# Leaving out the filler matmuls at the front of a four-layer graph network

## What was changed

Three `fill` steps of three products each go (two ahead of `turn0.0`, one between it and `m0`), and the 12 products at the start become 11. In records: 36 ahead of `turn0.0` become 22, and 6 behind it become none.

```diff
 ORDER = {
     "tensor": """
-        fill_a.1 fill_b.1 turn0.0 fill_c.1 m0 m1 gather0.0 vecs project0_a.0 project0_b.0 gather0.1 turn0.1 turn0.2
+        turn0.0 m0 m1 gather0.0 vecs project0_a.0 project0_b.0 gather0.1 turn0.1 turn0.2
...
-WARM_UPS = 12
-FILLERS = {"fill_a": 3, "fill_b": 3, "fill_c": 3}
+WARM_UPS = 11
...
             pe.wait_ge(s_consts, ONES)
-            def warm(n):
-                for _ in range(n):
-                    mm(flat(1, B)[:, 0:P], ones[:, :], ones[:, :], start=True, stop=True)
-
-            warm(WARM_UPS)
+            for _ in range(WARM_UPS):
+                mm(flat(1, B)[:, 0:P], ones[:, :], ones[:, :], start=True, stop=True)
 
             for step, g in program("tensor"):
-                if step in FILLERS:
-                    warm(FILLERS[step])
                 if step == "m0":
```

## What the kernel has to compute

```python
def norm(x): return maximum(_layernorm(x), 0)
x = x + L0(norm(x))   # w_i = q_i . sum_j adj_ij k_j / 16, softmax over i, times v
x = x + L1(norm(x))   # adj * exp(q k^T), rows normalised, times v (weights and biases)
x = x + L2(norm(x))   # y = h @ w, scores s_i + s_j through tanh, leaky, exp, times adj
x = x + L3(norm(x))   # two hypergraph convolutions, layer norm between them, + h
```

## Where the time went without the edit

| | |
|---|---|
| time, median of 3 | 106.87 us (106.87 to 107.14) |
| the profiled execution's own time | 107.18 us |
| its span on the slowest core (core 2) | 105.4 us |
| spans of the 8 cores | 103.9 to 105.4 us |
| TensorE busy, core 2 | 98.7 us, 94% of the span |
| share of the chain that ended last | PE 79% (products of ones 7%), ACT 9%, DVE 6% |
| DMA busy, 8 to 20 us, core 2 | 0.94 of its engines, 309 GB/s |
| core 1: last matmul ends, clock after it | 100.23 us; mean granted clock 0.80 in 102 to 104 us |

### Its profile

How to read it: one execution, slowest core, us unless ns; L and a number is a source line. 1 busy time by engine, 2 the same in 40 slices (tenths; PEclk the granted TensorE clock), 3 DMA queues, 4 the chain that set the end, 5 groups by cost and what they waited for, 6 DMA issues and landing times.

```text
span 105.4 us, 2267 instructions; the slowest of 8 cores (103.9 to 105.4 us)
## 1 busy us (share of the span) xinstructions
PE 98.7 (94%) x680; PEld 90.8 (86%) x680; DVE 79.2 (75%) x357; ACT 71.1 (67%) x196; POOL 62.0 (59%) x90
## 2 busy tenths in 40 slices
PE   6999999999999999999999997889999999999950
PEld 6999888988898798999899775679999999999920
DVE  0504869799999998977997898999584627498970
ACT  6113367974879998593564999999989949940000
POOL 4123256452977579994393314397688799897300
PEclk9999999999999999999999999999999999999999
DMA  3989999300000000000000000000000000000055
GB/s 99 267 257 290 319 351 342 129 0 0 3 0 3 0 6 0 3 0 0 0 6 0 0 0 0 0 3 6 0 3 0 0 6 0 0 0 0 0 201 198
DMA packets 3435, 6.57 MB, mean 62 GB/s; under 512 B 352, under 2 KB 1632, under 8 KB 3424
## 3 DMA queue, kind: packets, MB, share of 16 engines
q1 hardware_dynamic: 3424, 6.44, 18.8%
HBM read 5.39 MB, written 1.05 MB: 61 GB/s over the span
## 4 chain that ended last, share of the span: by engine, by line
PE 79%; ACT 9%; DVE 6%; issue 2%; DVEq 0%; POOL 0%; POOLq 0%
PE psum L841 64%; PE psum L898 7%; PE psum L837 7%; DVE XA L621 2%; ACT H L430 2%; ACT tT L437 2%; ACT ea L504 1%; DVE H L616 1%; ACT tT L515 1%; ACT vy L529 1%; DVE vy L785 1%; ACT hT_hi L443 1%; ACT psum L535 0%; ACT ecol L507 0%; DVE hT L606 0%
## 5 line engine op out<-in xcount | busy, mean ns | idle before, releaser
L311 POOL TENSOR_TENSOR rstd<-var,minus_half 128x2 f32<-128x2 f32 x12 | 8.9, 743 | 14.8 <-DVE var L577 8.5
L590 DVE TENSOR_TENSOR hT_lo<-psum,hT_hi 128x512 fp32r<-128x512 f32 x16 | 10.7, 684 | 6.9 <-ACT hT_hi L443 4.8
L443 ACT ACTIVATE hT_hi<-psum 128x512 fp32r<-128x512 f32 x12 | 6.9, 595 | 4.5 <-PE psum L837 4.4
L430 ACT ACTIVATE H<-XB,nmr,rstd 128x256 f32<-128x256 f32 x16 | 8.7, 594 | 1.1 <-DVE nmr L583 1.1
L841 PE MATMUL psum<-pw_lo,hidden_hi 128*128 128x258 f32 x32 | 9.4, 295 | 0.0
L841 PE MATMUL psum<-hT_lo,pw_hi 128*128 128x256 f32 x32 | 9.3, 291 | 0.0
L841 PE MATMUL psum<-pw_hi,hidden_lo 128*128 128x258 f32 x32 | 9.0, 283 | 0.0
L841 PE MATMUL psum<-pw_hi,hidden_hi 128*128 128x258 f32 x32 | 9.0, 282 | 0.0
L898 PE MATMUL psum<-ones 128*128 128x128 f32 x42 | 8.0, 376 | 1.0 <-POOL ones L291 1.0
L841 PE MATMUL psum<-hT_hi,pw_hi 128*128 128x256 f32 x32 | 8.9, 277 | 0.0
L841 PE MATMUL psum<-hT_hi,pw_lo 128*128 128x256 f32 x32 | 8.9, 277 | 0.0
(11 more groups left out here) (167 smaller groups left out, 352.2 us busy)
## 6 DMA issues: line engine op xcount, KB each, us to landing
XA<-in_x_dram SPq DMA_DIRECT2D x4, 256.0 KB, 7.4
raw<-in_w_dram SPq DMA_DIRECT2D x2, 512.0 KB, 10.3
out_dram<-XA SPq DMA_DIRECT2D x3, 256.0 KB, 2.2
raw<-in_wqk_dram SPq DMA_DIRECT2D x1, 524.0 KB, 4.8
raw<-in_wqk_dram SPq DMA_DIRECT2D x1, 513.0 KB, 5.8
adjT<-in_adjT_dram SPq DMA_DIRECT2D x4, 128.0 KB, 7.2
wv<-in_wv_dram SPq DMA_DIRECT2D x2, 256.0 KB, 7.7
adj<-in_adj_dram SPq DMA_DIRECT2D x1, 512.0 KB, 9.5
```

Source lines behind the costliest of these rows:

```text
L311: gp.tensor_tensor(rstd[g][:, :], var[g][:, :], minus_half[:, :], ALU.pow).then_inc(s_rstd[l], 1)
L430: sc.activation(H[g][:, b, :], X[l][g][:, b, :], ACT.Relu, bias=nmr[g][:, b:b + 1], scale=rstd[g][:, b:b + 1]).then_inc(s_h[l], 1)
L443: sc.activation(hT_hi[g][:, :, :, :], quarters(g, A), ACT.Copy).then_inc(s_hi[l], 1)
L590: v.tensor_tensor(hT_lo[g][:, :, :, :].rearrange("p c b n -> p (c b n)"), flat(g, A), hT_hi[g][:, :, :, :].bitcast(F32).rearrange("p c b n ...
```

## Forecast, written ahead of the run

TensorE was taken to bound the kernel, its front chain being the products of ones. The slowest core's gain, 0.6 us or up to 2 less what later x takes back, was put at about 0.8: 106.1 us, range 105.0 to 107.5.

## Measured

The kernel now needs 0.74% less time.

The changed kernel took 106.26 us (median of 13 runs) beside 106.89 us for the kernel before on the same chips: a ratio of 0.9926, 95% interval 0.9912 to 0.9939, so 0.74% or 0.6 to 0.8 us faster. The median's 13 runs hold three of 107.87, 109.55 and 115.33 us, in which one or two cores show a lower mean clock than the others; the ratio leaves them out, and the median of the other ten is 106.11 us.

The account below looks back on a forecast made before the run.

Parts of the forecast that it names:

- What the records cost: At TensorE's front, the 22 records that stay end near 6.0 us; M0 could start near 7.0, 2.1 us sooner than 9.13.
- What it brings in the real kernel: Over all cores, the slowest counts: 0.6 us faster or up to 2, about 0.8 expected; chance of faster 0.62.
- two cases: End of the slowest core: 0.6 us sooner if each execution has one late first-weight transfer, up to 2 us if not.
- the later x: Later transfers of x, with the DMA 0.94 busy to 20 us, take back part of the up to 2 us; no size.
- the late core: Core 6, waiting for the first weights until 8.73 us even with its fillers, keeps its end at 104.8 us.
- Which transfer: Before M0, late first weights hold core 6 until 8.73 us; later x takes back an unsized part of the gain elsewhere.
- The slower side: TensorE idle before M0 on core 6 drops its clock: about 109 us, 108 if it returns midway; chance of slower 0.24.
- The danger named: On core 6, M0 and M1 (3.73 us) at half speed after idling add up to 3.7 us to its 104.8.

## Afterwards

### Why the prediction was right

**What the records cost.** The prediction was that 22 slow records end near 6.0 us, four slow transposes follow to 6.9, and M0 could start 2.1 us sooner than 9.13 us. Right in its size. With M0 and M1 multiplied from constants and the front transfers lightened in both kernels, taking the 20 records out moved the time from 107.04 to 104.69 us, 2.35 us; M0's start on core 2 was 6.68 us, after four transposes of 1.05 us. That is the full price of the fillers on a core that no transfer holds. In the changed kernel itself the transposes of core 2 were already fast, 0.60 us, and M0 started at 6.27 us, 2.86 us sooner instead of 2.1: when the matmuls become fast changes from one execution to the next.

**What it brings in the real kernel.** The forecast was that only the slowest core counts, that one core with a late weight transfer keeps its time, and that about 0.8 us come off, to 106.1 us. Measured: 106.89 to 106.26 us, ratio 0.9926 (0.9912 to 0.9939). That 0.8 came so close is in part luck: it was chosen between two cases, 0.6 us with one such late core and up to 2 us without, less a term for the later x that was given no size. Nor did the late core stay where it was put, at a span of 104.8 us. In the changed kernel's profile the latest first weights held M0 only until 7.55 us instead of 8.73, that core ended at 103.7, and the slowest core of ten executions ended anywhere from 103.9 to 104.9 us. The main cause of the gain is that TensorE's own useless products had held the slowest core of the kernel before; the same constants and lighter transfers with the records still in changed nothing (107.04 us against 106.99 of the kernel before in the same comparison, ratio 1.0006). The main cause of its being 0.7 and not 2.2% is the landing of the front transfers. Without the records, with M0 and M1 freed of the weights and three later transfers of 128 KB gone, the kernel took 105.84 us (ratio 0.9891, 0.9867 to 0.9915); with 768 KB less in the first 1677 KB of the stream as well (x of pair 0 256 KB, two weights 524 and 513, adjT 128, wv0 256) it took 104.69 us (0.9784, 0.9762 to 0.9806). In the profile of the changed kernel the second slowest core waited 1.08 us for the first weights, and ended at 103.7 us, while a core that waited for none of this ended at 102.6.

**Which transfer.** This step was too narrow. It named the first weights as what holds the late core, and the later x as what takes something back. Both waits stand in the profiles, but neither is the floor. With M0 and M1 freed of the weights the kernel took 105.72 us (0.9859 to 0.9925), with the later x brought forward 105.86 (0.9871 to 0.9919), both intervals overlapping that of the changed kernel; with both edits it took 105.84, not the 104.8 to 105.3 that was expected of the two. There the slowest core waited 1.13 us for adjT of pair 0, which landed at 10.3 us. Only with fewer bytes in the queue did adjT come at 7.8 us at the latest, and the rest of the gain appear. All these transfers are issued by one engine, one behind the other; freeing TensorE of one shows the next. The slowest core of the changed kernel's profile met yet another: its x of pair 0 landed at 4.39 us (3.41 on core 2), TensorE waited 1.21 us for the H made from it, and M0 started at 6.95 instead of 6.27 us. The prediction had that only as a reason for a smaller gain on some cores, and no run lifted this wait, so its share of the time stays open. The Trainium skill says on its page "DMA: Bandwidth & Descriptors", section "Queues, rings and completion order", that each DMA engine takes its descriptors in ring order. The trace agrees: on core 2, the latest core in both profiles, adjT landed 2.5 us earlier when 768 KB in front of it were gone, and by estimate 768 KB take 2.5 us at the 309 GB/s that core 2 of the kernel before moved from 8 to 20 us.

**Halves do not add up.** A maximum over cores and transfers would give this. With only the 14 records ahead of the transposes out the kernel took 106.08 us (ratio 0.9922), with only the 6 behind them out 106.44 us (0.9944), and with all out 106.26 (0.9926). Where the fillers already end ahead of the landing, taking more of them out brings nothing: with the 6 still in, the slowest core waited 1.08 us for its weights all the same.

**The slower side.** The danger named was that TensorE, idle on the late core, drops to half speed and adds 3.7 us, to about 109 us. That sum mixes span and time: 104.8 and 3.7 us are a span of 108.5, and the time lies 1.8 us above the span (107.18 and 105.4 us), so it should have said 110.3. In the profiled execution it did not come: the core that waited 1.08 us then ran M0 and M1 in 3.73 us, as fast as before. Other executions leave the danger open. Of 30 without any of the 20 records, in the changed kernel and its four altered forms, four had one or two cores with a mean clock of 0.964 to 0.984, which ended at 105.7 to 107.8 us while their other cores ended by 104.7; of 66 with all the records in (the kernel before, as it is or with the same edits) whose clocks are known, none had this. At 0.964 over 107.8 us the loss is 3.9 us by estimate, the size of the danger named. Where in the span the clock was low, and whether the change causes it, no trace here shows.

### What to carry to other kernels

Products that fill TensorE's time ahead of data cost their whole length on every core whose data are there already, and in the kernel before the slowest core was such a core. Compare the end of the fillers with the landing of the data on every core, not on one. When a wait is removed and the time hardly moves, look for the next transfer in the same queue before blaming another engine: here one freed wait only uncovered the next, and bytes off the front brought what freeing single waits did not.

### What the runs showed that was not expected

The moment at which matmuls become fast differs between the cores of one execution by about 3 us. Windows of 1 us in which only the products of ones are counted, in the kernel before, core 2 and then core 1 (after each engine's busy time its instructions, counting those that cross an edge of the window; then granted clock, DMA share, GB/s):

```profile
4.00:5.00 1.00, 1.00 (x7) 1.00 (x7) 0.00 (x0) 0.00 (x0) 1.00 1.09 240
5.00:6.00 1.00, 1.00 (x6) 1.00 (x6) 0.00 (x0) 0.00 (x0) 1.00 0.89 222
6.00:7.00 1.00, 1.00 (x7) 1.00 (x6) 0.00 (x0) 0.00 (x0) 1.00 0.67 225
7.00:8.00 1.00, 1.00 (x10) 0.99 (x9) 0.00 (x0) 0.00 (x0) 1.00 0.93 294
```

```profile
4.00:5.00 1.00, 1.00 (x10) 1.00 (x10) 0.00 (x0) 0.00 (x0) 1.00 0.53 151
5.00:6.00 1.00, 1.00 (x12) 1.00 (x11) 0.00 (x0) 0.00 (x0) 1.00 0.92 237
```

From start to start a record took 0.227 us at first and 0.11 later, the ratio of the two clock levels, 1.2 and 2.4 GHz. Core 1 was fast from about 4.2 us on, core 2 only from about 7.1, both having multiplied without a pause since 0.98 us. The granted clock (1.00 in every row) does not show the slow part; the spacing of equal records does. The moment explains most of the spread of the spans before: core 1 was through its 36 records 1.4 us earlier and ended 1.5 us earlier, and on the seven cores that did not wait for weights M0 started between 7.73 and 9.13 us and the end came 95.9 to 96.3 us later. The Trainium skill, page "TensorE: Matmul & The Clock Gate", section "Part 1: The HAM clock gate (the "warmup" mystery)", tells that the array is throttled by default, that activity releases it, and that the moment varies between runs because it is not tied to the kernel's start. The trace agrees that the start is slow, that the speed comes while the array is busy, and that the moment varies, here between the cores of one execution as well; what sets the moment no trace here shows.

How late the first weights land also differs: TensorE or GpSimd was seen to wait for them until 6.0 us on one core and 8.7 on another of the same execution of the kernel before.
